# Graph layers with residual norms: node products four batches ahead, sixteen scatters ahead of the third phase, and an empty group of edges left out

## The edit

The constant AHEAD goes from 3 to 4: a node batch's product, square, variance and scaling are each done one batch earlier against the edge batches. The scatters that lead the third phase become 16, not 12, so 48 of 392 come before its first batch and the rest are spread over the 98 batches. The 50,000 edges are laid out such that the last group of the last batch in target order (the first group in phase one and in the scatters, which run in reverse) holds no edge: its two gathers, its scatter and its two adds are left out, and the semaphore counts follow. TensorE transposes group 1 in place of group 0 in batch 0 of phase one. The computation is otherwise the same.

```diff
--- before.py
+++ after.py
@@ -17,7 +17,7 @@
 NT = NPAD + EB
 LT = L + P
 RING = 4
-AHEAD = 3
+AHEAD = 4
 FILL = 8
 EARLY = NB // RING * RING - RING
 KB = 112
@@ -71,8 +71,12 @@
         self.ready()
 
 
+def sent(r, n):
+    return 64 * n - (16 if r == 0 else 0)
+
+
 def scattered_by(b):
-    first = (FILL + RING - 1) * G
+    first = (FILL + RING) * G
     return first + (ET - first) * (b + 1) // NB
 
 
@@ -333,7 +337,7 @@
             for b in range(NB - RING, NB):
                 store_h(b, b % RING)
                 n = b - NB + RING
-                sp.wait_ge(b_hs[n], 64)
+                sp.wait_ge(b_hs[n], sent(n, 1))
                 load_scatter(RING + n, n)
             for r in range(RING):
                 sp.wait_ge(p1_hout[r], 16 * turns(r))
@@ -356,7 +360,7 @@
                     sp.dma_start(axl[:, r, t, :], axe[t][ds(b * EB, EB), :].rearrange("(p g) d -> p (g d)", g=G)).then_inc(bb["in"][r], 16)
 
             for b in range(FILL, FILL + RING):
-                sp.wait_ge(b_hs[b % RING], 64 * (b // RING))
+                sp.wait_ge(b_hs[b % RING], sent(b % RING, b // RING))
                 load_scatter(b, b % RING)
             sp.wait_ge(a["run"], NB)
             sp.wait_ge(a["same"], NB)
@@ -364,7 +368,7 @@
                 load_keep(b, b, nf_row, bb["keep"])
                 load_srow(b, b, bb["srow"])
             for g in range(G):
-                sp.wait_ge(a_sc[g], 16 * NB)
+                sp.wait_ge(a_sc[g], 16 * (NB if g < G - 1 else NB - 1))
             for b in range(RING):
                 load_axe(b, b)
 
@@ -379,7 +383,7 @@
                     sp.wait_ge(bb["same"], done(b - RING))
                     load_srow(b, r, bb["srow"])
                 while scattered < NB and scattered_by(b - RING - 2) >= (scattered - RING + 1) * G:
-                    sp.wait_ge(b_hs[scattered % RING], 64 * (scattered // RING))
+                    sp.wait_ge(b_hs[scattered % RING], sent(scattered % RING, scattered // RING))
                     load_scatter(scattered, scattered % RING)
                     scattered += 1
 
@@ -387,14 +391,14 @@
                 sp.dma_start(fh[:, r, :].rearrange("p (c d) -> p c d", c=CH), h_rows[:, ds(b * CH, CH), :]).then_inc(f_in[r], 16)
 
             for r in range(RING):
-                sp.wait_ge(b_hs[r], 64 * turns(r))
+                sp.wait_ge(b_hs[r], sent(r, turns(r)))
             sp.wait_ge(bb["sums"], NB)
 
             def load(b, r, k):
                 if isinstance(b, int) and b == 0:
                     for n in range(RING):
                         load_h(n, n)
-                    sp.wait_ge(b_sc, 64 * NB)
+                    sp.wait_ge(b_sc, 64 * NB - 16)
                 elif not (isinstance(b, int) and b < RING):
                     sp.wait_ge(f_diff, done(b - RING))
                     sp.wait_ge(f_first, done(b - RING))
@@ -428,6 +432,8 @@
                     pool.wait_ge(idx_rest, 16)
                 after(pool, p1_xT, done(b - RING))
                 for g in range(2 * G):
+                    if b == 0 and g % G == 0:
+                        continue
                     half_row = (g // G) * D
                     nc.gpsimd.indirect_dma_start(rows[:, r, g % G, half_row:half_row + D], None, x,
                                                  at(gidx[:, b * 2 * G + g:b * 2 * G + g + 1])).then_inc(p1_gath[r], 16)
@@ -441,7 +447,9 @@
 
             def scatter_h(b, g):
                 r, col = b % RING, b * G + g
-                if g == 0:
+                if b == 0 and g == 0:
+                    return
+                if g == (1 if b == 0 else 0):
                     pool.wait_ge(b_hin[r], 16 * (b // RING + 1))
                 nc.gpsimd.indirect_dma_start(hd, at(sput[:, col:col + 1]), hsc[:, r, g * D:(g + 1) * D],
                                              None).then_inc(b_hs[r], 16)
@@ -456,7 +464,7 @@
             for b in range(NB):
                 pool.wait_ge(phase["a"]["addi"], done(b))
                 pool.wait_ge(phase["a"]["sums"], done(b))
-                for g in range(G):
+                for g in range(G if b < NB - 1 else G - 1):
                     after(pool, a_sc[g], 16 * b)
                     add("a", b, g, axe[g], a_sc[g])
 
@@ -511,7 +519,7 @@
             def square(m, r):
                 q = r % 2
                 act.wait_ge(n_mm, done(m))
-                after(act, p1_var, lap(m - 4))
+                after(act, p1_var, lap(m - AHEAD - 1))
                 nc.scalar.activation(sqn[:, q, :], half(pD, q), ACT.Square).then_inc(n_sq, 1)
 
             def deviation(b, q):
@@ -538,8 +546,8 @@
 
             def first_pass(b, r, k):
                 old = last_of(b, r, k)
-                if inside(b + 2):
-                    square(b + 2, (r + 2) % RING)
+                if inside(b + AHEAD - 1):
+                    square(b + AHEAD - 1, (r + AHEAD - 1) % RING)
                 if not (isinstance(b, int) and b == 0):
                     copy(*old)
                 if inside(b + 1):
@@ -550,9 +558,9 @@
                 message(b, r, k)
                 relu(b, r, k)
                 deviation(b, r % 2)
-            for m in range(2):
+            for m in range(AHEAD - 1):
                 square(m, m)
-                deviation(m - 2, m)
+                deviation(m - AHEAD + 1, (m + 1) % 2)
             act.wait_ge(cols_made, 1)
             evac(0, 0, 0)
             over(act, NB, first_pass, tail=1)
@@ -704,14 +712,14 @@
 
             def node(m, r, k):
                 q = r % 2
-                dve.wait_ge(p1_recip, lap(m - 2))
+                dve.wait_ge(p1_recip, lap(m - AHEAD + 1))
                 after(dve, n_hout[r], 16 * k)
-                v.tensor_tensor(groups(hdr[:, r, :]), groups(half(pD, q)), spread(inv[:, q, G:G + CH]), ALU.mult).then_inc(n_hd, 1)
+                v.tensor_tensor(groups(hdr[:, r, :]), groups(half(pD, q)), spread(inv[:, 1 - q, G:G + CH]), ALU.mult).then_inc(n_hd, 1)
 
             def node_variance(m, r):
                 q = r % 2
                 dve.wait_ge(n_sq, done(m))
-                return v.tensor_reduce(var[:, q, G:G + CH], groups(sqn[:, q, :]), AX.X, ALU.add)
+                return v.tensor_reduce(var[:, 1 - q, G:G + CH], groups(sqn[:, q, :]), AX.X, ALU.add)
 
             def scan_max(b, r, k):
                 q = r % 2
@@ -770,20 +778,21 @@
                 steps(b, r, k, 1)
                 if not (isinstance(b, int) and b < 2):
                     finish(*older, 1)
-                if inside(b + 1):
-                    node(*next_of(b, r, k))
+                if inside(b + AHEAD - 2):
+                    node(*next_of(b, r, k, AHEAD - 2))
                 if not (isinstance(b, int) and b < 1):
                     norm(*old)
-                if inside(b + 2):
-                    ins = node_variance(b + 2, (r + 2) % RING)
+                if inside(b + AHEAD - 1):
+                    ins = node_variance(b + AHEAD - 1, (r + AHEAD - 1) % RING)
                 scan_max(b, r, k)
                 if not (isinstance(b, int) and b < 1):
                     ins = variance_of(b - 1, (r - 1) % RING)
                 ins.then_inc(p1_var, 1)
             node_variance(0, 0).then_inc(p1_var, 1)
-            roots(-1, 0)
-            node_variance(1, 1).then_inc(p1_var, 1)
-            node(0, 0, 0)
+            for m in range(AHEAD - 2):
+                roots(m - AHEAD + 2, (m + 1) % 2)
+                node(m, m, 0)
+                node_variance(m + 1, m + 1).then_inc(p1_var, 1)
             over(dve, NB, first_pass, tail=1)
             end = NB - 1
             roots(NB, (NB + 1) % 2)
@@ -927,10 +936,11 @@
                     pe.sem_inc(holds, 1)
 
             def turn(b, r, k):
-                hold(p1_gath[r], 128 * (k + 1))
+                hold(p1_gath[r], 128 * (k + 1) - (32 if r == 0 else 0))
                 hold(p1_xTs, done(b - 1))
                 for g in range(G):
-                    ins = nc.tensor.transpose(pT[:, g * P:(g + 1) * P], rows[:, r, g, :], ident[:, :])
+                    like = 1 if isinstance(b, int) and b == 0 and g == 0 else g
+                    ins = nc.tensor.transpose(pT[:, g * P:(g + 1) * P], rows[:, r, like, :], ident[:, :])
                 ins.then_inc(p1_xT, 1)
 
             def nodes(m, r, k):
@@ -1058,9 +1068,17 @@
     import concourse.bacc as bacc
     from concourse.bass_utils import run_bass_kernel_spmd
 
-    def padded(a, fill):
+    whole = (NB - 1) * EB
+    shared = (E - whole) // (G - 1)
+    assert (E - whole) % (G - 1) == 0 and shared <= P
+
+    def padded(a, fill, twin):
         full = np.full((L,), fill, a.dtype)
-        full[:a.shape[0]] = a
+        full[:whole] = a[:whole]
+        end = full[whole:].reshape(P, G)
+        end[:shared, 0:G - 1] = a[whole:].reshape(shared, G - 1)
+        if twin:
+            end[:, G - 1] = end[:, G - 2]
         return full
 
     def shifted(a, n, fill):
@@ -1081,7 +1099,7 @@
     x_full = np.zeros((NPAD, D), x.dtype)
     x_full[:N] = x
```

(2 more changed lines are left out.)

## What the kernel has to compute

```python
def reference(x, src, dst, edge_weight, W_edge, b_edge, W_res, b_res, alpha_train):   # x [100000, 64], 50000 edges, dst sorted
    def layer0(x):
        x_i, x_j = x[dst], x[src]
        msg = relu(concatenate([x_i, x_j - x_i], -1) @ W_edge + b_edge)
        agg = segment_max(msg, dst, num_segments=100000)
        agg = where(isfinite(agg), agg, 0.0)
        return agg + x @ W_res + b_res

    def layer1(x):
        alph = clip(sigmoid(alpha_train), 1e-07, 1.0 - 1e-07)
        ax = segment_sum(edge_weight[:, None] * x[dst], src, 100000)
        ax = alph * segment_sum(edge_weight[:, None] * ax[dst], src, 100000)
        return clip(nan_to_num(ax - x, nan=0.0, posinf=1e5, neginf=-1e5), -10.0, 10.0)

    x = layernorm(x + layer0(x))
    return layernorm(x + layer1(x))
```

## The kernel as it stood

| | |
|---|---|
| time, median of 3 | 3275.46 us (3274.65 to 3284.42) |
| the profiled execution | 3269.11 us, span 3267.4 us |
| busy share | GpSimd (POOL) 76%, TensorE (PE) 71%, VectorE (DVE) 50%, ScalarE (ACT) 25% |
| chain that ended last | POOL 46%, issue 17%, DMA 13%, DVE 11%, PE 9%, ACT 2% |
| phases on GpSimd | gathers 2.7 to 1003.1 us, scatters from 1006.1, adds to `axe` 1048.9 to 1780.2, scatters from 1780.5, adds to `ax` 1802.6 to 2990.3 |
| mean granted TensorE clock | 0.714 of full speed |

### One profiled run, no edit

How to read it: one execution, slowest core, us unless ns; L and a number is a source line. 1 busy time by engine, 2 the same in 40 slices (tenths; PEclk the granted TensorE clock), 3 DMA queues, 4 the chain that set the end, 5 groups by cost and what they waited for, 6 DMA issues and landing times.

```text
span 3267.4 us, 50001 instructions
## 1 busy us (share of the span) xinstructions
PE 2311.5 (71%) x12152; PEld 1901.6 (58%) x12152; DVE 1648.4 (50%) x6518; ACT 806.6 (25%) x2164; POOL 2498.5 (76%) x2071
## 2 busy tenths in 40 slices
PE   6777777777776565656563877777777776763998
PEld 5656565565654555555553867776767766761333
DVE  6666667666766444444442433233333333322998
ACT  3444444444442000000000000000000000002999
POOL 7777777777777888888888778888888878886443
PEclk8777777777776555555555877777777777776999
DMA  7666666666775555555554545545544544434887
GB/s 208 206 206 205 206 206 208 205 204 205 222 212 167 89 88 88 88 88 87 88 86 83 130 103 108 109 98 109 109 109 98 109 108 109 98 75 107 297 298 255
DMA packets 410867, 479.58 MB, mean 147 GB/s; under 512 B 164690, under 2 KB 253394, under 8 KB 410818
## 3 DMA queue, kind: packets, MB, share of 16 engines
q1 hardware_dynamic: 216946, 311.68, 31.6%
q0 software_dynamic: 150528, 64.35, 18.0%
q10 hardware_dynamic: 43344, 103.04, 8.4%
HBM read 298.33 MB, written 180.49 MB: 147 GB/s over the span
## 4 chain that ended last, share of the span: by engine, by line
POOL 46%; issue 17%; DMA 13%; DVE 11%; PE 9%; ACT 2%; SPq 0%; DVEq 0%; ACTq 0%; POOLq 0%
POOL ax L439 15%; POOL early L432 12%; POOL axe L439 11%; POOL hd L446 8%; DMA ax<-sums,addi_b 8%; DMA axe<-sums,addi_a 4%; PE pQ L952 4%; DVE late L874 3%; PE pD L941 2%; DVE early L734 2%; DVE late L881 2%; PE pD L1029 1%; ACT early L526 1%; DVE late L899 1%; DVE late L843 1%
## 5 line engine op out<-in xcount | busy, mean ns | idle before, releaser
L432 POOL DMA_INDIRECT early<-in_x,gidx x784 | 760.0, 969 | 239.3 <-issue 238.2
L439 POOL DMA_INDIRECT ax<-sums,addi_b x392 | 617.9, 1576 | 132.4 <-issue 116.2
L439 POOL DMA_INDIRECT axe<-sums,addi_a x392 | 612.0, 1561 | 119.6 <-issue 104.7
L1029 PE MATMUL pD<-vals,early 128*128 128x64 f32 x1960 | 337.2, 348 | 300.1 <-ACT sums L583 300.0
L583 ACT ACTIVATE sums<-pD 128x256 f32<-128x256 f32 x196 | 75.1, 383 | 1866.8 <-DMA ax<-sums,addi_b 1115.5
L1029 PEld LDWEIGHTS pD<-vals,early 128*128 128x128 f32 x1960 | 323.3, 260 | 320.0 <-issue 320.0
L1007 PE MATMUL pB<-ident,middle 128*64 128x128 f32 x3136 | 468.8, 322 | 31.4 <-DMA middle<-axe 31.4
L446 POOL DMA_INDIRECT hd<-hsc,sput x392 | 381.8, 974 | 123.5 <-issue 104.3
L1007 PEld LDWEIGHTS pB<-ident,middle 128*64 128x64 f32 x3136 | 445.4, 168 | 40.7 <-issue 31.6
L843 DVE SCALAR_TENSOR_TENSOR early<-srow,scolf,pQ 128x128 f32<-128x128 int32 (+3 forms) x392 | 198.2, 543 | 500.0 <-PE pD L1029 500.0
L952 PE MATMUL pQ<-early 112*128 112x225 f16 x1568 | 279.6, 362 | 212.3 <-DVE tot L756 209.3
(11 more groups left out here) (119 smaller groups left out, 3109.7 us busy)
## 6 DMA issues: line engine op xcount, KB each, us to landing
srow<-in_src_row SPq DMA_DIRECT2D x294, 256.0 KB, 3.9
middle<-axe SPq DMA_DIRECT2D x392, 128.0 KB
axe<-zero ACTq DMA_DIRECT2D x96, 512.0 KB
late<-in_xt SPq DMA_DIRECT2D x98, 256.0 KB, 3.7
hd<-late SPq DMA_DIRECT2D x98, 256.0 KB, 4.5
ax<-zero ACTq DMA_DIRECT2D x98, 256.0 KB
keep<-nf_row SPq DMA_DIRECT2D x196, 128.0 KB, 3.1
late<-hd SPq DMA_DIRECT2D x98, 256.0 KB, 3.0
```

Source lines behind the costliest of these rows:

```text
L432: nc.gpsimd.indirect_dma_start(rows[:, r, g % G, half_row:half_row + D], None, x, at(gidx[:, b * 2 * G + g:b * 2 * G + g + 1])).then_inc(p ...
L439: nc.gpsimd.indirect_dma_start(table_, at(addi[ph][:, col:col + 1]), sums[:, b % 2, g, :], None, compute_op=ALU.add).then_inc(into, 16)
L1029: ins = nc.tensor.matmul(half(pD, q)[:, i * D:(i + 1) * D], lhs, vals[:, q, j * D:(j + 1) * D], start=(j == i), stop=(j == js[-1]))
```

## Expected

GpSimd's queue of indirect transfers was taken to set the pace of the first three phases. Terms of 7.5, 2.7 and 3.1 us sum to 13.3 us less, giving 3262 us, range 3255 to 3270.

## Measured

Change in run time: -0.39%.

| | before | after |
|---|---|---|
| median of 7 runs each | 3275.46 us (3269.25 to 3284.42) | 3262.99 us (3258.78 to 3268.01) |
| ratio | | 0.9961, 95% interval 0.9950 to 0.9971 |
| the profiled execution | 3269.11 us, span 3267.4 us | 3265.53 us, span 3263.8 us |

The interval stands for 9.5 to 16.4 us less. So the traces are read for where time goes inside them, and the sizes are taken from the timed runs where these can tell.

A forecast was written before the change was run, and what follows sets the result against it.

The forecast's parts named there:

- The five transfers: GpSimd's queue, first three phases: two gathers, one scatter and two adds fewer through the empty group, worth 7.5 us.
- The wait for the last node store: GpSimd before the first scatter: the store starts a batch earlier, idle falls from 3.01 to 0.3 us, worth 2.7 us.
- the 1.65 us before the second scatter: GpSimd's idle time ahead of the second scatter: expected to stay, so no gain was counted.
- The leading scatters: Ahead of the third phase: four extra scatters (5.1 us) fit partly into 3.41 us of waiting for first sums, worth 3.1 us.
- I expect about as many: Third phase: its waits for sums, 11 of 16.2 us in all before, stay about as many.
- the slack of the first sums of phase two: Start of phase two: first sums, copied at 1041.4 us, are 7 us ahead of the first add, so that mostly holds.
- the second phase start 6.5 us earlier: Start of phase two: expected 6.5 us earlier, named as what could eat the gain.
- The prologue: Start of phase one: an extra node product delays the first transposes by about 4 us, off GpSimd's path.
- The slower outcome: Third phase: SyncE waits for a later scatter before loading tables, 1.3 us every second batch, giving 3300 us; slower chance 0.04.

## Looking back

### Why the prediction was right in its sum and off in three of its terms

The main cause of the 12.5 us: GpSimd issues its indirect transfers one after the other almost without a break until the last phase, so what counts is how many there are and how long it stands still between phases. Five transfers fewer are 7.5 us of it by their count, the two gaps ahead of the first scatters 4.1 us, and the rest is what was left of the wait for the first sums. With only the empty group left out the kernel took 7.9 us less than before (ratio 0.9976); with only the node products one batch further ahead 5.9 us less (0.9982); with only the 16 leading scatters 1.3 us less, not distinct from nothing (0.9996). These three add up to 15.1 us, which the intervals of some 3 us on each do not tell from 12.5. The forecast was 3262 us by a sum of 13.3 us, and 3262.99 us was measured.

**The five transfers, put at 7.5 us.** Two gathers of 1.27 us, a scatter of 1.29 us and two adds of 1.87 us with their issue time. The group alone gave 7.9 us (4.6 to 11.1). Right, but not without limit: with four groups left out in place of one the gathers ended 7.5 us earlier as counted, yet GpSimd then waited 7.3 us for the last node store and 7.9 us for edge rows, and the kernel gained 12.0 us where the count gives 22.7. The compute chain of phase one takes nearly as long as the gathers: its last transposes start at 1003.6 us with four groups out and at 1003.8 with one. So one group is about what it lets through.

**The wait for the last node store, put at 2.7 us.** Node products one batch further ahead should let that store start a batch earlier. The mechanism was right: the store is issued at 993.6 us, not at 1002.9, and the 3.01 us ahead of the first scatter fell to 0.30. The size was too small. The forecast kept the 1.65 us before the second scatter, which came with it: it is 1.65 us in each trace where the first scatter waits 3 us with AHEAD at 3 (before, group alone, lead alone), and 0.30 us in those with AHEAD at 4. The term is 4.1 us, and with only the node products further ahead the kernel took 5.9 us less (2.9 to 8.8). What the second scatter stands for in those 1.65 us no trace names.

**The leading scatters, put at 3.1 us.** Four more scatters ahead of the third phase should fill the wait of 3.41 us for its first sums. That wait went, as forecast, but the step "I expect about as many" waits for sums failed. There are eleven before and after, but the forecast had already booked one of them as gain: the others went from ten of 12.8 us to eleven of 17.1 us in the full change (15.2 and 14.0 us in two other traces with 16 leading scatters, 14.0 and 13.7 us in two others with 12). Each follows from two batches of table loads that SyncE issues back to back in a step without a scatter reload, beside which the step's last add lands after 5.7 to 6.8 us and not 3.2. With more scatters done ahead, 3.51 per step are left instead of 3.55, and with one reload for four scatters a step without a reload comes every 1 / (1 - 3.51 / 4) = 8.2 steps instead of every 8.9; the waits come every 97 us, with one exception, instead of every 110. Over three traces of each kind the lead gave 1.8 us, with the two sets overlapping. When the second load was held until the step's last add had landed, all eleven waits vanished, the kernel took 3252.1 us, and 12 leading scatters in place of 16 then cost 3.4 us by the medians and 2.6 us in the traces: about the full term.

**A wait that the forecast did not have.** With the scatters starting 3.65 us earlier, the edge rows of their fifth batch, loaded behind the end of phase one, are not there in time: 1.16 us of idle in place of 0.30, and 2.19 and 1.70 us in the two kernels with the same phase one and the second load held. The forecast looked at the slack of the first sums of phase two alone. That slack held: the first sums were copied at 1041.2 us (1041.4 before) and the first add started at 1044.6 us (1048.9), so 7.5 us of slack became 3.4. It also had the second phase start 6.5 us earlier, where the traces have 4.3 us.

**The prologue, put at 4 us later transposes, at no cost.** TensorE's first transposes start at 32.2 us, 31.9 before; its first input landed 1.4 us earlier after the change, so the delay is 1.7 us. No wait of GpSimd came of it, as said.

**The slower outcome,** a late wait in every second batch and 3300 us, did not come. The forecast named the right queue, SyncE's, and the wrong trigger: not a later scatter that it waits for, but a step in which it has none to wait for.

With the terms as the traces count them, 7.5 + 4.1 + 1.8 - 0.9 is 12.5 us. The forecast's 13.3 us came near because its missed gap (+1.4) and its missed give-backs (-1.3 and -0.9) nearly cancel, which is luck. That the count meets the measured 12.5 us to the tenth is luck too: the two profiled executions differ by only 6.85 us up to the last add of the third phase, as that of after also has gathers slower by 1.4 us in all, a scatter longer by 1.2 us and more of the late waits.

What stays open: why the timed runs of the kernel before lie 6 us above its profiled execution, and whether the scatter of 2.20 us belongs to the change (there is one in the traces of the full change and of the node products alone, and one of 1.73 us with four groups left out, but the full change with the third phase's loads kept apart has none over 1.2 us). Open too is whether the late landings come from two loads in a row or from a load beside the step's last add.

### What to carry to other kernels

Where one in-order queue paces a kernel, price a change by that queue's own durations plus issue time, then go to each place where it meets the other engines and read who arrives how long before whom: that slack is all that an earlier queue can use. When work moves within such a queue, look at what the other queues do in the steps that it leaves without work; a loader that is throttled only by a side task runs ahead as soon as that task skips a turn, and one plain wait on the consumer's progress, here worth as much as the whole change, stops it.

### What the runs showed of the hardware that was not expected

- The last indirect add of a step lands after 3.2 us in the median. It took 5.7 to 6.8 us in the eleven steps of the full change where SyncE issued two batches of loads (each 4 x 128 KB, a 128 KB and a 256 KB broadcast row) within some 6 us, and 5.6 to 6.4 us in the ten such steps before. With the second batch held until that add had landed, 7.5 us after the first, no last add took over 3.3 us with 16 leading scatters and one took 4.3 us with 12. The other adds of a step landed after up to 5.3 us even so.
- Which engine TensorE waits for in phase one can change altogether between traces whose code of the phase is the same (VectorE 88 times and gathers 16 times before; 60 and 69 times with only the 16 leading scatters), while the end of the gathers moves by 0.7 us.
- After a wait of 3.0 us ahead of an indirect scatter the next one had 1.65 us of idle before it, in three kernels alike, but after a wait of 7.3 us with four groups left out it had not.
